# Gated mix between the scan and the soft mixture of experts: batch 0 gated inside the last scan sequence, tiles handed on in SBUF, the chosen index counted

## The edit

In the last sequence of the scan, batch 0 is already complete in DRAM. The new kernel loads its two outputs, the weights and x of batch 0 there, computes the gate on TensorE and ScalarE in the last period but one, and the mixed rows on GpSimd in and after the last period. The output of the last-but-one sequence is loaded in the last period; the output projection of the last sequence moves into `mix_phase`, and its rows stay in SBUF instead of going through DRAM. The old scan tiles are used again under new names. In the threshold, the comparison adds up its own result, and a second pass multiplies |x| by (position equals this count); four full-length passes per batch and channel half (comparison, difference, weighted sum, mask) become three. The turns of x and masked x all come after the last projection.

```diff
...
-    return (old.get((p, r), []) if done else []) + (new.get((p, r), []) if more else []) + step
+    gates = [("g", k, r - 1, cc) for cc in range(KC)] if not more and p == DC - 2 and r in (1, 2) else []
+    return (old.get((p, r), []) if done else []) + (new.get((p, r), []) if more else []) + step + gates
...
-BACK = [("o", GROUPS - 1, cc, h) for h in range(HALVES) for cc in range(KC)]
...
+FIRST_GATE_AT = {8: 0, 13: 1}
+FIRST_DIF_AT = (6, 7)
...
+class LateTiles:
+
+    def __init__(self, nc, ctx, first):
+        def sb(name, shape):
+            return ctx.enter_context(nc.sbuf_tensor("late_" + name, shape, F32, side="right"))
+
+        self.uc, self.outw = sb("uc", [P, 2, DC, SEQ]), sb("outw", [P, DC, DM])
+        first.xin.append(sb("xin1", [P, KC, TAPS - 1 + SEQ]))
+        self.gb, self.prb, self.rv = sb("gb", [P, KC]), sb("prb", [P, KC]), sb("rv", [P, KC, BATCH])
+        slots = first.inwf[:].rearrange("p s k t c -> p s (k t c)")
+        self.gw = slots[:, 0, :].rearrange("p (k c) -> p k c", k=2 * KC)
+        self.pw = slots[:, 1, 0:KC * DM].rearrange("p (k c) -> p k c", k=KC)
+        self.gate_first = [[slots[:, 1, KC * DM:KC * DM + CT], first.xw[:].rearrange("p d c x -> p (d c x)")],
+                           [first.dtw_wide[:, h, :] for h in range(2)]]
+        self.y_first, self.back_first = self.uc[:, 0, 0:KC, :], self.uc[:, 0, KC:2 * KC, :]
+        self.x1_first, self.yf_late = first.xin[0][:, :, TAPS - 1:], first.xin[1][:, :, TAPS - 1:]
+        self.outw_in, self.weights_in, self.y_in, self.yf_in, self.dif_first, self.mul_first, self.mix_first = (
+            ctx.enter_context(nc.semaphore("late_" + n)) for n in (
+                "outw_in", "weights_in", "y_in", "yf_in", "dif_first", "mul_first", "mix_first"))
+
+    def load(self, sp, a, y_all):
+        for dst, src in ((self.y_first, y_all[0]), (self.back_first, y_all[1])):
+            sp.dma_start(dst, src).then_inc(self.y_in, 16)
+        for dst, name in ((self.gw, "gatew"), (self.gb[:], "gateb"), (self.pw, "projw"), (self.prb[:], "projb"),
+                          (self.rv[:], "temb_T")):
+            sp.dma_start(dst, a[name]).then_inc(self.weights_in, 16)
+        sp.dma_start(self.x1_first, a["xT"][:, :, 0:SEQ]).then_inc(self.weights_in, 16)
+
+    def load_late(self, sp, y_all):
+        sp.dma_start(self.yf_late, y_all[2]).then_inc(self.yf_in, 16)
...
+                    if n == GROUPS and p == 0:
+                        bank, use = USES["u", k, DC - 1, HALVES - 1]
+                        sp.wait_ge(bank_ready[bank], use)
+                        sp.wait_ge(yo_stored, 16 * HALVES * (GROUPS - 2))
+                        late.load(sp, a, y_all)
+                    if n == GROUPS and p == DC - 1:
+                        z_used(k)
+                        sp.wait_ge(yo_stored, 16 * HALVES * (GROUPS - 1))
+                        late.load_late(sp, y_all)
...
-            for h in range(HALVES):
-                store_out(GROUPS - 1, h)
-            sp.wait_ge(yo_stored, 16 * HALVES * GROUPS)
...
+            def first_gates(k, h, cc):
+                out, done = claim(("g", k, h, cc))
+                pe.wait_ge(late.y_in, 2 * 16)
+                pe.wait_ge(late.weights_in, 6 * 16)
+                for c in range(2 * KC):
+                    rhs = (late.y_first[:, c, h * CT:(h + 1) * CT] if c < KC else
+                           late.back_first[:, c - KC, (1 - h) * CT:(2 - h) * CT][:, ::-1])
+                    mm = nc.tensor.matmul(out, late.gw[:, c, cc * P:(cc + 1) * P], rhs, start=(c == 0), stop=(c == 2 * KC - 1))
+                mm.then_inc(done, 1)
...
+            def first_gate(k, h):
+                for cc in range(KC):
+                    x, free = ready(act, "g", k, h, cc)
+                    nc.scalar.activation(late.gate_first[h][cc], x, ACT.Sigmoid, bias=late.gb[:, cc:cc + 1]).then_inc(free, 1)
...
+                    if k == GROUPS - 1 and p == DC - 2 and r in FIRST_GATE_AT:
+                        if FIRST_GATE_AT[r] == 0:
+                            act.wait_ge(late.weights_in, 6 * 16)
+                        first_gate(k, FIRST_GATE_AT[r])
+                        nc.scalar.preload_act_table_set("natural_log_exp_and_others")
...
+            def first_dif(c):
+
+                pool.wait_ge(late.y_in, 2 * 16)
+                freed(pool, *(("g", GROUPS - 1, h, cc) for h in range(HALVES) for cc in range(KC)))
+                own = late.y_first[:, c, :]
+                nc.gpsimd.tensor_tensor(own, own, late.back_first[:, c, ::-1], ALU.subtract).then_inc(late.dif_first, 1)
+
+            def first_mul(c):
+
+                pool.wait_ge(late.dif_first, c + 1)
+                for h in range(HALVES):
+                    own = late.y_first[:, c, h * CT:(h + 1) * CT]
+                    nc.gpsimd.tensor_tensor(own, own, late.gate_first[h][c], ALU.mult).then_inc(late.mul_first, 1)
+
+            def first_add(c):
+
+                pool.wait_ge(late.mul_first, HALVES * (c + 1))
+                own = late.y_first[:, c, :]
+                nc.gpsimd.tensor_tensor(own, own, late.back_first[:, c, ::-1], ALU.add).then_inc(late.mix_first, 1)
...
+                    if w + 1 == PERIODS and r in FIRST_DIF_AT:
+                        first_dif(FIRST_DIF_AT.index(r))
...
+            for c in range(KC):
+                first_mul(c)
+            for c in range(KC):
+                first_add(c)
...
-        yf, yb, x1 = (sb(n, [P, KC, TOKENS]) for n in ("yf", "yb", "x1"))
-        xm_t = yf[:].rearrange("p k (b t) -> p k b t", b=BATCH)
-        dif = sb("dif", [P, NC, KC, CT])
-        gate, y = (sb(n, [P, 2, KC, CT]) for n in ("gate", "y"))
-        mag, share = sb("mag", [P, 2, SEQ]), sb("share", [P, 2, SEQ])
-        cum, ones = sb("cum", [P, 2, SEQ]), sb("ones", [P, SEQ])
-        below = sb("below", [P, 2, SEQ + 1])
...
+        uc, outw = late.uc, late.outw
+        gw, pw, gb, prb, rv = late.gw, late.pw, late.gb, late.prb, late.rv
+        x1_late = sb("x1", [P, KC, SEQ])
+        x1 = [late.x1_first, x1_late[:]]
+        gate = sb("gate", [P, CB, KC, CT])
+        ones, iota = sb("ones", [P, SEQ]), sb("iota", [P, SEQ])
         stat = sb("stat", [P, BATCH * KC, 8])
-        turn_sb = sb("turn_sb", [P, 2, CT])
-        whole = sb("whole", [P, 2, CT])
-        pg = ps("pg", [P, 2, KC, CT])
+        scratch = first.bc[:].rearrange("p j i t -> p (j i) t")
+        yb, mag, share, cum = (scratch[:, KC * i:KC * (i + 1), :] for i in range(4))
+        yf = late.yf_late
+        xm_t = [uc[:, 0, KC:2 * KC, :], uc[:, 0, 0:KC, :]]
+        dif = uc[:, 1, 0:KC, :]
+        whole = uc[:, 1, KC:2 * KC, :].rearrange("p k (h t) -> p (k h) t", h=CB)
+        turn_sb = first.inwz
...
+            def out_proj(h):
+
+                bank = pg[:, 1] if h else pp
+                for cc in range(KC):
+                    if h == 0:
+                        pe.wait_ge(res_done, cc + 1)
+                    for dc in range(DC):
+                        mm = nc.tensor.matmul(bank[:, cc, :], outw[:, dc, cc * P:(cc + 1) * P], uc[:, 1, dc, h * CT:(h + 1) * CT],
+                                              start=(dc == 0), stop=(dc == DC - 1))
+                    mm.then_inc(out_mm, 1)
+
+            def gate_sums(h):
+
+                if h == 1:
+                    pe.wait_ge(out_read, KC)
+                for cc in range(KC):
+                    for k in range(KC):
+                        nc.tensor.matmul(pg[:, h, cc, :], gw[:, k, cc * P:(cc + 1) * P], forward(k, h), start=(k == 0), stop=False)
+                    pe.wait_ge(out_read, KC * (h + 1))
+                    for k in range(KC):
+                        mm = nc.tensor.matmul(pg[:, h, cc, :], gw[:, KC + k, cc * P:(cc + 1) * P], reverse(k, h),
+                                              start=False, stop=(k == KC - 1))
+                    mm.then_inc(gate_mm, 1)
...
+            pe.wait_ge(late.weights_in, 6 * 16)
+            project(0)
+            project(1)
+            pe.wait_ge(late.outw_in, 16 * GROUPS)
+            out_proj(1)
+            out_proj(0)
+            pe.wait_ge(late.yf_in, 16)
             gate_sums(0)
             gate_sums(1)
-            pe.wait_ge(loaded_c, 4 * 16)
-            project(0)
-            project(1)
-            gate_sums(2)
-            gate_sums(3)
-            for g in range(TG):
-                turn(g)
             project(2)
             project(3)
-            for g in range(TG, 4 * TG):
+            pe.wait_ge(consts_in, 2 * 16)
+            pe.wait_ge(res_done, KC * NC)
+            for g in range(4 * TG):
...
             for cc in range(KC):
                 magnitudes(0, cc)
             for cc in range(KC):
                 shares(0, cc)
-            sigmoids(2)
-            sigmoids(3)
+            out_rows(1)
+            out_rows(0)
+            sigmoids(0)
+            for u in range(KC):
+                piece_high(u)
+            sigmoids(1)
             act.wait_ge(kept["loaded_phi"], 16)
```

(121 more changed lines are left out.)

82 lines of the change are left out of this document (28 added, 54 removed).

## The computation

```python
# end of the scan layer, for each batch
y = (scan + uc * Dp) * silu(z);  y_f = y @ outproj_f          # likewise y_b, flipped back in time
g = sigmoid(concat([y_f, y_b], -1) @ gate_w + gate_b)
x = x + (g * y_f + (1.0 - g) * y_b) @ proj_w + proj_b

# mask: per batch and channel, along the 1024 tokens
ax = abs(x);  p = ax / sum(ax);  pi = exp(2.0 * p)
cum = cumsum(pi / sum(pi)) + 0.001
chosen_idx = sum(cum <= random_value)
xm = x * (ax >= ax[chosen_idx])

# soft mixture of experts on xm: dispatch softmax over the batch axis, combine softmax over the slots
x = x + ffn(xm)
```

## The kernel as it stood

| | |
|---|---|
| median of 3 runs | 1574.45 us (1574.15 to 1578.2) |
| the profiled execution's own time | 1577.74 us |
| its span in the trace | 1575.5 us |
| TensorE busy, share of the span | 1188.5 us, 75% |
| VectorE busy | 1168.5 us, 74% |
| ScalarE busy | 766.0 us, 49% |
| GpSimd busy | 917.2 us, 58% |
| mean granted TensorE clock | 0.86 of full speed |

### One profiled run, no edit

The page is one execution under the profiler, slowest core; times in us unless marked ns, Lnnn a source line. Parts: engine busy times, 40 slices in busy tenths (PEclk is TensorE's granted clock), DMA queues, the critical chain, the costliest instruction groups (busy, mean ns, idle before and its releaser), DMA issues. The chain is left out here.

```text
span 1575.5 us, 14568 instructions
## 1 busy us (share of the span) xinstructions
PE 1188.5 (75%) x4900; PEld 663.6 (42%) x4900; DVE 1168.5 (74%) x1029; ACT 766.0 (49%) x1018; POOL 917.2 (58%) x410
## 2 busy tenths in 40 slices
PE   6899982897659887288883763445663999999998
PEld 4788820232113332033221210111232778787887
DVE  4433356999999999999999999995277654544544
ACT  5333364677555675457755554441134543333440
POOL 4420017999999999999999999983355000000000
PEclk9999995898769998698987766666885999999999
DMA  5133016442365232633233343210502230301102
GB/s 188 47 114 107 27 59 280 147 160 69 147 214 187 76 130 105 253 140 114 108 135 125 153 152 133 88 45 14 208 27 64 97 134 1 134 0 54 66 27 79
DMA packets 44415, 173.73 MB, mean 110 GB/s; under 512 B 5681, under 2 KB 10289, under 8 KB 31554
## 3 DMA queue, kind: packets, MB, share of 16 engines
q1 hardware_dynamic: 44354, 172.98, 29.8%
HBM read 138.89 MB, written 34.08 MB: 110 GB/s over the span
## 5 line engine op out<-in xcount | busy, mean ns | idle before, releaser
L1057 POOL TENSOR_TENSOR scan_dbu<-scan_rep,scan_bc 128x1024 f32<-128x1024 f32 x256 | 597.3, 2364 | 43.2 <-DMA scan_rep<-dd_rows 36.6
L996 ACT ACTIVATE scan_hs<-scan_rep,scan_neg_a 128x1024 f32<-128x1024 f32 x256 | 285.4, 1118 | 347.4 <-DVE scan_hc L1115 305.8
L1105 DVE TENSOR_TENSOR_SCAN scan_hs<-scan_hs,scan_dbu 128x1024 f32<-128x1024 f32 x192 | 439.0, 2286 | 11.3 <-ACT scan_hs L996 10.9
L904 PE MATMUL scan_ysum<-scan_hc,scan_sel 128*32 128x512 f32 x1024 | 176.3, 821 | 236.0 <-DVE scan_hc L1115 235.9
L1115 DVE TENSOR_TENSOR scan_hc<-scan_hs,scan_bc 128x1024 f32<-128x1024 f32 x192 | 234.9, 1223 | 6.1
L904 PEld LDWEIGHTS scan_ysum<-scan_hc,scan_sel 128*32 128x32 f32 x1024 | 36.3, 132 | 356.2 <-issue 356.2
L829 PE MATMUL scan_pb<-scan_xin,scan_inwf 128*128 128x512 f32 x384 | 172.8, 604 | 0.0
L1063 POOL TENSOR_TENSOR scan_hc<-scan_hc,scan_bc 128x1024 f32<-128x1024 f32 x64 | 151.1, 2361 | 12.9 <-DVE scan_hc L1105 12.6
L1105 DVE TENSOR_TENSOR_SCAN scan_hc<-scan_hs,scan_dbu 128x1024 f32<-128x1024 f32 x64 | 145.8, 2278 | 11.2 <-POOL scan_dbu L1057 11.2
L829 PEld LDWEIGHTS scan_pb<-scan_xin,scan_inwf 128*128 128x128 f32 x384 | 72.4, 193 | 103.3 <-issue 103.3
L32 PE MATMUL ffn_sl<-ffn_tanh_s,xm_s 128*128 128x512 f32 x384 | 106.0, 411 | 2.3 <-DVE ffn_tanh_s L1814 2.3
(11 more groups left out here) (186 smaller groups left out, 1626.6 us busy)
## 6 DMA issues: line engine op xcount, KB each, us to landing
scan_rep<-dd_rows SPq DMA_DIRECT2D x64, 1024.0 KB, 5.6
scan_bc<-bc_rows SPq DMA_DIRECT2D x32, 512.0 KB, 5.9
dd_rows<-scan_dd SPq DMA_DIRECT2D x16, 1024.0 KB, 3.8
ffn_wt<-in_ew SPq DMA_DIRECT2D x16, 1024.0 KB, 7.8
scan_inwf<-fold SPq DMA_DIRECT2D x12, 512.0 KB, 3.8
cond<-scan_bc SPq DMA_DIRECT2D x16, 256.0 KB, 3.2
scan_xin<-cond SPq DMA_DIRECT2D x4, 1024.0 KB, 7.5
y_all<-scan_yo SPq DMA_DIRECT2D x8, 512.0 KB, 3.1
```

What stands on the lines that cost most here:

```text
L904: mm = nc.tensor.matmul(ysum[i * D32:(i + 1) * D32, h, :], sel[:], hc[:, (s0 + i) % HCR, h * CT:(h + 1) * CT], start=False, stop=last, til ...
L996: nc.scalar.activation(hs[:, s % HSR, :], rep[:, e % REPS, 0, :], ACT.Exp, scale=neg_a[:, k % 2, NI * dc + i, r // NI:r // NI + 1]).then_i ...
L1057: nc.gpsimd.tensor_tensor(dbu[:, s % DBR, :], rep[:, e % REPS, 1, :], bc[:, j, 0, :], ALU.mult).then_inc(dbu_done, 1)
L1105: nc.vector.tensor_tensor_scan(states, hs[:, s % HSR, :], dbu[:, s % DBR, :], 0.0, ALU.mult, ALU.add).then_inc(scan_done, 1)
```

## A guess before measuring

No engine is full in the 124 us after the scan; TensorE's order was taken to set batch 1's last residual. Savings of 40 + 6 less charges of 3 + 3 give 40 us less: 1534 us, 1522 to 1550 in 8 of 10 cases.

## On the chip

The edit saved 3.1% of the run time.

The changed kernel takes 1526.68 us (median of 4 runs, 1525.71 to 1527.75) against 1575.29 us for the kernel before in the same comparison (4 runs): the ratio is 0.9689, 95% interval 0.9672 to 0.9706, so 3.1% faster. The profiled executions themselves, 1577.7 and 1525.7 us, lie 52 us apart; 48.6 us is the difference of the medians.

The account below looks back on a forecast made before the run.

Parts of the forecast that it names:

- The path in the stage: Stage after the scan: TensorE's order (project batch 0, output projection, gate and project batch 1) sets batch 1's last residual, 42 us.
- From the scan to batch 1's last residual add: 42 us of products, 4 us mix and last add, 3 us entry: 49 us in place of 89.3, 40 us less.
- The gate work inside the scan: Last sequence of the scan: the gate's table loads and 16 products may hold the scan by 3 us.
- The threshold: Batch 1's threshold: difference and weighted sum become one pass and the partner pass shrinks, about 6 us less.
- The queue of batch 0's turns: ScalarE: batch 0's turns now queue beside batch 1's threshold, charged at 3 us.
- The sum: Whole kernel: 40 + 6 - 3 - 3 = 40 us less, with the last layer unchanged.
- The strongest way to the other side: TensorE runs the serial 42 us at half clock (42 us more), gate work stalls the scan further: about 1580 us; slower: 0.04.

## Looking back

### Why the prediction was right

**The main cause.** The medians fell by 48.6 us (1575.3 to 1526.7), and in the two traces the stage between the scan and the last layer lost 50.9 us. Of these, 43.7 us lie between the end of the scan and batch 0's last residual add. Before, that stretch took 52.0 us: output projection of the last sequence, its store, the loads, batch 0's gate, its projection. After, it takes 8.4 us, its projection alone. Three undoings in the changed kernel size the parts: with batch 0 gated after the scan again the kernel took 1540.1 us, 13.5 us more; with its loads there too the stage grew by another 17.4 us; with the last projection, store and reload put ahead of the stage the kernel took 1545.2 us, 18.5 us more. All three together made it 1571.5 us (0.9954 of the kernel before, in the same comparison), where the kernel before with only the new threshold is at 0.9967. These two also differ in who mixes batch 1 (VectorE or GpSimd), and the stretch in which that is done took 32.9 and 32.7 us, so no part of the gain shows there.

**The path in the stage: right.** The prediction said that TensorE's order (project batch 0, project the last sequence's rows, gate batch 1, project batch 1) would set batch 1's last residual add, in 42 us of products. The trace shows them from 1090.5 to 1133.6 us with one wait of 1.4 us, so 41.7 us of products. The stretch between the two batches' last residual adds took 37.3 us before and 36.0 us after, although the 14 us of output projection moved into it. Before, TensorE waited 10.3 us in it for residual adds that stood behind batch 0's threshold in VectorE's order; now that threshold runs beside the output projection. The undoings confirm it: with the old, longer threshold the stretch stays 36.0 us, as with the gate or the loads moved back. With the output projection out of it, it fell by 4.5 us only, to 31.5 us, and TensorE waited 7.3 us for VectorE's mix: with 14 us less of products VectorE's chain sets the end, so the two chains lie only a few us apart.

**From the scan to batch 1's last residual add: mis-sized.** 3 us were charged from the end of the scan to the first product; it took 0.5 us, as GpSimd had mixed batch 0 before VectorE finished and no store is waited for. 4 us were charged for the mix and the last add; the wait for the mix took 1.4 us and the add ended 0.8 us behind the last product. The whole way took 44.4 us, not 49.

**The gate work inside the scan: no cost found.** 3 us were charged. The scan took 843.3 us before and 843.7 us after. VectorE waited 0.5 us twice for a decay behind the gate's table loads. The scan's length scatters from 839.9 to 845.1 us between traces, with and without the gate work, so a cost of a few us could hide in it.

**The threshold: right number, wrong reason, and so by luck.** 6 us less were put down to batch 1's difference and weighted sum becoming one pass and a partner pass getting shorter. From batch 1's last residual add to the last layer the time did fall from 34.8 to 28.8 us. But with the old passes put back into the changed kernel it is 30.6 us: counting is worth 1.8 us there, and 4.2 us come from what else changed in that stretch. What did is seen in batch 1's passes: running sum, comparison, difference and weighted sum took 18.7 us in the kernel before and 14.6 us in the changed kernel with the same passes, where GpSimd splits batch 0's masked x before them and not beside them. The prediction took its prices from passes beside a busy GpSimd and gave the whole saving to the counting. The comparison did not get shorter either: with its own result added up it took 1.22 us where the old one took 0.71 us, both with GpSimd idle.

One counting pass took 1.22 us with GpSimd idle and 2.1 to 2.3 us beside it. The Trainium skill, page "SBUF — State Buffer", section "SBUF: two separate sides", has it that VectorE and GpSimd share one pair of ports under an exclusive lock, held for a whole instruction, that the loser is blocked, and that a VectorE pass with two SBUF inputs takes part in this against a GpSimd pass that reads SBUF. The traces agree: a GpSimd pass of 512 columns took 1.06 us where VectorE ran no such pass beside it, and 1.22 + 1.06 us is the length of a counting pass beside one. No run moved GpSimd's part by itself.

**The queue of batch 0's turns: a cost that never came.** 3 us were charged for ScalarE. It had turned all that does not need batch 1's mask by 1153.3 us, before VectorE had the first half of that mask at 1155.6 us, and VectorE waited 3.4 us for batch 1's exponentials, as before (3.3 us).

**The balance.** The sum was 40 us less; the parts above would have made it 40 + 4.6 + 2.6 + 3 = 50 us, and the stage and the scan together lost 50.5 us in the traces. The medians are only 48.6 us apart, as the traced execution of the kernel before was 2.5 us above its median. The misses were all charges that were too high, so the time came out 7 us below the forecast of 1534 us.

**The strongest way to the other side did not come.** It needed the products of the stage at half clock. The granted clock was 1.00 (2.4 GHz) from 1090 to 1135 us. Other kernels of this study did have stretches at the lower level, and each cost a few us: 3.0 us in the first projection with the old threshold put back, 2.6 us over 32 records behind a wait of 16 us for the loads. None ran the whole chain at it.

### What to carry to other kernels

When one stage waits for another, ask first which of its inputs are complete long before, and do their part inside the stage that has idle engines: here a gate of 14 us of products, 15 us of waiting for loads and an 8-instruction mix on GpSimd left the scan within its scatter. Then order the rest so that the engine with most work in the stage (here TensorE) never waits, and let the long vector chain of the first batch run beside it. A pass saved on a vector engine is worth its length only where that engine sets the path: by the traces the counting was worth 5.6 us in the old order and 1.8 us in the new. And a pass that met a busy GpSimd took nearly twice its own length (1.22 against 2.1 to 2.3 us), so take the price of a pass from a row with the same neighbour.

### What the hardware showed that was not expected

The same projection, 8 records after the same 1.8 us gap, took 3.67 us in one profiled execution and 6.71 us in another, of a kernel whose products up to there are the same: the granted clock from 1090 to 1100 us was 1.00 in the one and 0.69 in the other. What decided it is not known. After 16 us without products it was 0.50 to 0.54, near the lower of the two levels (1.2 GHz), and 32 records took 16.55 us in place of 13.97. The Trainium skill, page "TensorE: Matmul & The Clock Gate", section "Part 1: The HAM clock gate", calls the throttled state the default, which activity releases; the stretch behind the 16 us wait agrees. Two adds of 512 columns on VectorE took 5.59 us beside GpSimd's passes of 1024 columns, where two multiplies of the same size just before them took 1.28 us.
